# A two-layer graph network on one core: the one-hots of two edge passes built on VectorE

### What does this kernel compute?

```python
def _gat_pass(h, src, dst, n):                       # first pass, 4 heads of 64
    logits = leaky_relu(a_src[src] + a_dst[dst], 0.2)
    alpha = _segment_softmax(logits, dst, n)         # over the edges of one destination
    return segment_sum(h[src] * alpha[:, :, None], dst, n)

def _attention_pass(q, k, v, s2, d2, n):             # second pass, one head of 256
    logits2 = einsum('ec,ec->e', q[d2], k[s2]) * scale
    alpha2 = _segment_softmax(logits2, d2, n)
    return segment_sum(v[s2] * alpha2[:, None], d2, n)

def _typed_pass(...):                                # third pass, 8 heads of 32
    alpha = sum(xs_j * att_src[etype]) + sum(xd_i * att_dst[etype])
    alpha = where(alpha >= 0, alpha, 0.2 * alpha)
    a = exp(alpha - m[dst]); a = a / denom[dst] * ew[:, None]
    return segment_sum(xs_j * a[:, :, None], dst, n)
```

### What was edited?

In the first and third pass VectorE now builds the upright one-hots of four visits in one comparison of a row of counts with the edges' positions, into a ring of 12; the turns on TensorE, the copies on ScalarE and the bf16 identity are gone. PSUM bank 7 becomes a fourth bank for sums, which the third pass gets for the first time. The links of the chain stand in other visits, and the expansion of a batch ends at its tenth visit instead of its fifteenth. In the second pass the ring of weighted one-hots holds 8 blocks instead of 4.

```diff
-        self.masked_at = {"gat": 3, "attn": 7, "typed": 3}[name]
-        self.max_at = 13
+        self.masked_at = {"gat": 0, "attn": 7, "typed": 0}[name]
+        self.max_at = 13 if self.dot else 11
...
-EXPAND_AT = (0, 0, 0, 0, 2, 4, 6, 7, 8, 10, 11, 12, 14, 15, 16, 16, 16)
+EXPAND_AT = (0, 0, 0, 2, 4, 6, 8, 10, 12, 14, 16, 16, 16, 16, 16, 16, 16)
+ONEHOTS = 12
...
-    SB = 4 if ph.name == "gat" else 3
+    SB = 3 if ph.dot else 4
+    sum_banks = (0, 1, 2, 7)
...
-        return ps[:, w % SB, 0:ph.WS]
+        return ps[:, sum_banks[w % SB], 0:ph.WS]
...
-        return m.onehots[:, v % 4, :] if ph.dot else m.onehots[:, v % 8, :]
+        return m.onehots[:, v % 8, :] if ph.dot else m.onehots[:, v % ONEHOTS, :]
...
-    turned_onehots = ps[:, 7, 0:4 * P]
...
                     else:
-                        act.wait_ge(S["onehots_turned"], (k + 1 - HOT) * 4)
+                        act.wait_ge(S["expanded"], k + 1 - HOT)
...
-                if v >= 5 and v % 2:
-                    act.wait_ge(S["summed"], (v - 3) // 2)
+                if v >= 9 and v % 2:
+                    act.wait_ge(S["summed"], (v - 7) // 2)
...
-            def copy_onehots(j):
-
-                act.wait_ge(S["onehots_turned"], j + 1)
-                if j >= 2:
-                    act.wait_ge(S["summed"], 2 * (j - 1))
-                at = j % 2 * 4
-                nc.scalar.activation(m.onehots[:, at:at + 4, :], turned_onehots.rearrange("p (v n) -> p v n", n=P), ACT.Copy).then_inc(S["onehots"], 1)
...
-                if not ph.dot and v % 4 == 1 and 0 <= v + 3 < VISIT_END:
-                    copy_onehots((v + 3) // 4)
...
-            def turn_onehots(j):
-
-                if j:
-                    pe.wait_ge(S["onehots"], j)
-                for i in range(4):
-                    k, g = divmod(4 * j + i, G)
-                    last = nc.tensor.matmul(turned_onehots[:, i * P:(i + 1) * P], onehot_t(k)[:, g * P:(g + 1) * P], m.ident16[:, :], start=True, stop=True)
-                last.then_inc(S["onehots_turned"], 1)
...
-                if not ph.dot and v % 4 == 0 and 0 <= v + 4 < VISIT_END:
-                    turn_onehots((v + 4) // 4)
...
+            def onehots(j):
+                k, g = divmod(4 * j, G)
+                if g == 0:
+                    dve.wait_ge(S[f"tables{k % TB}"], (k // TB + 1) * 16)
+                if j >= 3:
+                    dve.wait_ge(S["summed"], 2 * (j - 2))
+                at = 4 * j % ONEHOTS
+                nc.vector.tensor_tensor(m.onehots[:, at:at + 4, :], m.iota[:, :].unsqueeze(1).to_broadcast([P, 4, P]),
+                                        column(k, 0)[:, g:g + 4].unsqueeze(2).to_broadcast([P, 4, P]), ALU.is_equal).then_inc(S["onehots"], 1)
...
-            summing = {"gat": [(0, 1, source_logits), (1, 1, middle_part), (2, 1, low_part), (3, 1, leaky)],
+            summing = {"gat": [(0, 1, source_logits), (0, 1, middle_part), (1, 1, low_part), (1, 1, leaky)],
                        "attn": [],
-                       "typed": [(0, 1, source_logits), (1, 1, middle_part), (2, 1, low_part), (2, 1, type_one), (3, 1, leaky)]}[ph.name]
+                       "typed": [(0, 1, source_logits), (0, 1, middle_part), (1, 1, low_part), (1, 1, type_one), (1, 1, leaky)]}[ph.name]
...
-                (6, 1, scan_ahead), (7, 1, scan_back), (8, 1, ends), (8, 1, turn_ends), (9, 1, run_scans), (9, 1, from_others),
-                (10, 1, join), (10, 1, carry), (11, 1, turn_joined), (11, 1, join_first), (12, 1, join_last),
+                (5, 1, scan_ahead), (5, 1, scan_back), (6, 1, ends), (6, 1, turn_ends), (7, 1, run_scans), (7, 1, from_others),
+                (8, 1, join), (8, 1, carry), (9, 1, turn_joined), (9, 1, join_first), (10, 1, join_last),
                 (15, 1, shift)])
...
+                if not ph.dot and v % 4 == 2 and 0 <= v + 2 < VISIT_END:
+                    onehots((v + 2) // 4)
...
-        m.onehots = sb("onehots_or_distances", [P, 8, P])
-        m.dist = m.onehots[:, 4:8, :]
+        m.onehots = sb("onehots_or_distances", [P, ONEHOTS, P])
+        m.dist = m.onehots[:, 8:12, :]
```

More of the change, by code:

```diff
@@ L139, in _ @@
             c.step(nc.vector.tensor_scalar(m.ident[:, :], m.iota[:, :], m.pcol[:, 0:1], None, ALU.is_equal))
-            nc.vector.tensor_copy(m.ident16[:, :], m.ident[:, :])
 class Phase:
@@ L362, in onehot @@
                 if v == VISIT_END - 1:
-                    act.wait_ge(S["summed"], (v - 3) // 2)
-                nc.scalar.activation(m.onehots[:, v % 4, :], m.dist[:, v % 4, :], ACT.Relu,
+                    act.wait_ge(S["summed"], (v - 7) // 2)
+                nc.scalar.activation(m.onehots[:, v % 8, :], m.dist[:, v % 4, :], ACT.Relu,
                                      scale=m.neg_weight[:, k % 2, g:g + 1], bias=m.weight[:, k % 2, g:g + 1]).then_inc(S["onehot"], 1)
@@ L1973, in build_program @@
         m.iota, m.pcol, m.ident = sb("iota", [P, P]), sb("pcol", [P, 1]), sb("ident", [P, P])
-        m.ident16 = sb("ident16", [P, P], BF16)
         m.half, m.ones = sb("half", [P, 1]), sb("ones", [P, P])
```

### What does the profiler show before the change?

One profiled execution on the slowest core, in us unless ns is written; L12 is line 12 of the kernel. 1 busy time (PEld: TensorE's weight loads), 2 busy tenths in 40 slices (PEclk: granted clock), 3 DMA queues, 4 the chain that ended last, 5 costly groups with the idle time before them and its releaser, 6 DMA issues. The chain is left out here.

```text
span 4943.3 us, 74586 instructions
## 1 busy us (share of the span) xinstructions
PE 3248.7 (66%) x16149; PEld 2297.0 (46%) x16149; DVE 2823.6 (57%) x9213; ACT 1689.1 (34%) x5030; POOL 2643.7 (53%) x2963
## 2 busy tenths in 40 slices
PE   5355555656667467777777778645656666655999
PEld 4244333434445344444444445423434444444998
DVE  6344444455557555555555557845555565556886
ACT  2222222333335444554455456411111111111332
POOL 3555555555540346655555552565555555553787
PEclk8666667777779778888888889967777777778999
DMA  4444444444443433333333333644434344433221
GB/s 133 142 131 126 128 116 126 135 116 132 130 119 92 128 92 110 109 113 106 104 102 108 101 101 119 197 120 113 116 112 115 112 119 118 110 110 94 68 72 53
DMA packets 290358, 561.82 MB, mean 114 GB/s; under 512 B 85318, under 2 KB 183278, under 8 KB 289998
## 3 DMA queue, kind: packets, MB, share of 16 engines
q0 software_dynamic: 115872, 326.30, 24.0%
q10 hardware_dynamic: 101462, 168.49, 11.0%
q1 hardware_dynamic: 72664, 63.00, 4.5%
HBM read 479.67 MB, written 77.89 MB: 113 GB/s over the span
## 5 line engine op out<-in xcount | busy, mean ns | idle before, releaser
L484 PE MATMUL psum<-big,onehots_or_distances 128*128 128x264 f32 (+2 forms) x5280 | 2068.3, 505 | 1102.9 <-ACT onehots_or_distances L385 425.1
L484 PEld LDWEIGHTS psum<-big,onehots_or_distances 128*128 128x128 f32 x5280 | 1032.6, 237 | 1346.6 <-issue 656.1
L279 POOL DMA_INDIRECT big<-table_attn,src_by_edge x782 | 741.7, 948 | 765.2 <-SPq L272 363.4
L279 POOL DMA_INDIRECT big<-table_gat,src_by_edge x782 | 740.4, 947 | 591.5 <-SPq L272 354.5
L279 POOL DMA_INDIRECT big<-table_typed,src_by_edge x782 | 742.6, 950 | 582.1 <-SPq L272 348.5
L680 DVE TENSOR_TENSOR acc<-acc,psum 128x264 f32 (+2 forms) x1320 | 559.9, 424 | 672.3 <-DMA acc<-in_edges_dram,acc 226.0
L385 ACT ACTIVATE onehots_or_distances<-psum 128x512 f32<-128x512 f32 x440 | 262.6, 597 | 1868.3 <-remote 575.9
L657 DVE TENSOR_TENSOR big<-big,psum 128x512 f32<-128x512 f32 x880 | 597.0, 679 | 196.5 <-ACT psum L347 100.3
L438 PE MATMUL psum<-big,onehot_t 128*128 x2640 | 505.8, 306 | 178.5 <-issue 119.5
L532 DVE SCALAR_TENSOR_TENSOR dot_products<-psum,big 128x258 f32<-128x258 f32 x880 | 365.6, 422 | 426.6 <-PE psum L438 241.5
L356 ACT ACTIVATE onehots_or_distances<-iota,tables 128x128 f32<-128x128 f32 x880 | 344.1, 391 | 545.6 <-DMA skip_rows<-big 226.9
(11 more groups left out here) (289 smaller groups left out, 4364.8 us busy)
## 6 DMA issues: line engine op xcount, KB each, us to landing
onehot_t<-onehots ACTq DMA_DIRECT2D x73, 512.0 KB
big<-visit_positions ACTq DMA_DIRECT2D x55, 512.0 KB
onehots<-big ACTq DMA_DIRECT2D x37, 512.0 KB
big<-onehots ACTq DMA_DIRECT2D x37, 512.0 KB
big<-in_x_dram SPq DMA_DIRECT2D x98, 128.0 KB, 2.7
big<-table_gat,src_by_edge POOLq DMA_INDIRECT x782
big<-table_attn,src_by_edge POOLq DMA_INDIRECT x782
big<-table_typed,src_by_edge POOLq DMA_INDIRECT x782
```

What stands on the lines that cost most here:

```text
L279: pool.indirect_dma_start(X[:, t % RING, :], None, ph.table, bass.IndirectOffsetOnAxis(ap=m.src[:, t:t + 1], axis=0)).then_inc(S[f"rows{t ...
L484: last = nc.tensor.matmul(sum_ps(w), onehot_at(v), rows, start=(v % 2 == 0), stop=(v % 2 == 1))
```

### How fast was the old version?

| | |
|---|---|
| median of 3 runs | 4939.07 us (4930.42 to 4951.65) |
| the profiled execution | 4945.21 us |
| its span in the trace | 4943.3 us |
| PE matmul busy | 3248.7 us (66%) |
| PE weight loads busy | 2297.0 us (46%) |
| VectorE (DVE) busy | 2823.6 us (57%) |
| ScalarE (ACT) busy | 1689.1 us (34%) |
| GpSimd (POOL) busy | 2643.7 us (53%) |

### What did the forecast say?

In-order streams waiting for each other bound the two passes. 425 us less half of 299 us, about 230 after other waits, and 10 for the ring: 4939 - 240 = about 4700 us, between 4480 and 4900.

### Faster or slower?

Change in run time: -1.8%.

The changed kernel takes 4846.41 us as the median of 8 runs (4833.36 to 4864.76), the kernel before 4933.81 us in the runs beside it (4923.66 to 4951.65): a ratio of 0.982, with a 95% interval of 0.9799 to 0.9841. That is 87 us off, where 240 were forecast. From the first gather of one pass to the first gather of the next, the first pass went from 1528.2 to 1501.6 us and the second from 1517.8 to 1495.0; from the first gather of the third pass to the end it went from 1749.5 to 1699.4.

A forecast was written before the change was run, and what follows sets the result against it.

The forecast's parts named there:

- The one-hot's loop bounds the passes: First and third pass: TensorE waits 425 us for ScalarE's late copies of turned one-hots; removing the loop removes those waits.
- 425 us less what other waits take over, 230 in the end: TensorE's summing matmuls: 425 - 150 = 275 us saved, about 230 once exponentials and ring take over some waiting.
- The comparisons, 299 us, half of it on the path: VectorE, first and third pass: 440 comparisons at 0.679 us, 299 us, half into idle time, half on the path.
- More visits between the links that cross engines shorten VectorE's idle time: Chain links in first and third pass: wider spacing should shorten VectorE's idling; no size of its own given.
- The fourth sum bank in the third pass shortens VectorE's idle time: Third pass sums: a fourth bank should shorten VectorE's idling, 232 us of 800 ahead of the additions; no saving given.
- The second pass's ring, 10 us: Second pass: the longer ring of weighted one-hots is worth little, perhaps 10 us.
- The other side: VectorE sets the pace and all 299 us count: VectorE's stream: all 299 us on the path, about half of 425 us back, about 5025 us; slower had chance 0.14.

### Why was the prediction only half right?

The direction was right, the time lay in the range, and the size was wrong by nearly three times: 240 us forecast, 87 measured. **The main cause: the waits that the change removes were not made by what it removes.** TensorE waited 425 us for ScalarE's copies of the one-hots because the copies waited for TensorE's own signal that the turns were done, and while GpSimd ran indirect gathers that signal came late, by 9 us in the case read closely. With the gathers replaced by loads of the same bytes, and the turns and copies left as they were, TensorE's wait for the copies was 8.1 us, and the copies started 76 us late in all instead of 1153. The change took this one waiter away and left the stops in place. VectorE, which adds TensorE's sums to the accumulator, met late signals there already before (its additions started 543 us late in all in the two passes; 727 after), so TensorE then waited for VectorE instead of ScalarE: ahead of the small matmul behind the running maxima 906 us, where 74 had been. Over the whole span TensorE's idle time did not fall at all, from 1695 to 1800 us.

- **The one-hot's loop bounds the passes: "TensorE turns four, ScalarE copies them, TensorE uses them".** This is the step that failed. The loop showed the wait but did not make it: a copy takes 0.597 us, and 8.1 us of the 425 were left when the gathers were gone. The row of the copies had "remote" as the largest end of their own idle time, 576 of 1868 us, and not TensorE's turns; that was there to be asked about.
- **425 us less what other waits take over, 230 in the end.** The forecast let 45 us move. The runs' differences give about 165 that did not: the 87 measured, 30 that the comparisons cost and 48 that the links cost, if these simply add. So about 260 of the 425 us moved to other waits. With the links and the expansion put back in their old visits, TensorE waited 208 us for the comparisons, 71 more than before for the scaled rows and 166 more for the maxima.
- **The comparisons, 299 us, half of it on the path.** The price was right (300.8 us, 0.684 us each against 0.679). Of it only 30 us stood on the path: with the comparisons left out after the first three groups of four visits in each pass the kernel took 4816.97 us instead of 4846.41. VectorE stood idle for late signals anyway.
- **More visits between the links that cross engines shorten VectorE's idle time.** The links are the steps of the chain that finds the running maxima. For the kernel's time this was wrong in sign. With the links and the expansion put back in their old visits, the rest of the change in place, the kernel took 4798.52 us instead of 4846.41. The new links stand just behind the batch's first addition in VectorE's stream, the one that the late signal holds (652 of the 727 us by which additions started late), and TensorE then waits for them: 906 us ahead of the small matmul of the maxima, 288 with the old links. That the place of the links does it, rather than the expansion's, which went back in the same run, is read from these waits and not tried alone.
- **The fourth sum bank in the third pass shortens VectorE's idle time.** It gives an addition one more pair of visits of slack, about 3 us at 1.5 us a visit, but a stop read closely lasted 8 us. The additions' idle time in 800 us of the third pass was 232 us before and 222 after. No run tries the bank alone.
- **The second pass's ring, 10 us.** That pass shortened by 23 us; with the ring back at 4 blocks in the changed kernel it took 1499.3 us against 1495.0. The ring is not most of it, and the rest is open.
- **The other side: VectorE sets the pace and all 299 us count.** It did not happen with the gathers. It is what happens without them: with loads in place of the gathers the kernel took 3784.26 us without the change and 4048.8 us with it. The change pays only while the gathers leave VectorE idle.

### What carries over to other kernels?

A wait that an instruction shows tells who waited, not who was slow: look whether what it waits for had long ended by the profile, and whether many signals of one engine then come at once. If so, taking that waiter away moves the wait to the next one, and the price of the change is the part to forecast. Work put on an engine that stands idle for such signals is nearly free there, and stops being so once the signals come on time: here the change gains 87 us with the gathers and loses 264 with loads in their place. So it pays to look for the cause of the late signals first; no run here shows how to be rid of it with the gathers kept.

### What did the runs show of the hardware?

- During runs of indirect gathers, signals of TensorE's matmuls arrived late, four of them within 0.3 us and the first 12.8 us after its matmul's end as the trace works it out. With direct loads of the same bytes, by SyncE or by GpSimd through the same queue, no addition of these passes started over 1 us after its matmuls' ends and VectorE's being free. Why a gather does this is not settled, nor whether the matmul or only its signal is late.
- TensorE is not the only one held. SyncE checks a register value once for every four tiles, which takes 0.018 us at the median. In the first and third pass it took over 0.5 us 34 times before the change and 81 times after it, and never in the three runs with loads in place of the gathers. So what a gather holds up may be something that several engines share.
- Comparisons with both operands in SBUF lengthen the gathers' issue: 0.984 and 0.988 us on average in the first and third pass, 0.946 in the middle and 1.44 at most, against 0.947 and 0.950 before the change and 0.950 and 0.954 with the comparisons left out after the first three groups. The Trainium skill, "SBUF — State Buffer", section "Who interferes with whom", says that such an operation of VectorE contends with what GpSimd reads from SBUF. The trace agrees in the sign; about 0.035 us a gather, 27 us in a pass of 782, is all that it makes here.
